# Wo projection emitted at the end of its own block, and activation scaling moved into the transposing matmul

### What is the reference?

```python
scores = q @ k.T * scale                       # 16 heads of 64, window +-128, token 0 global
out = softmax(where(mask, scores, -inf)) @ v
x = x + layernorm(out @ Wo.T)

def act_quant(x):                              # per row
    scale = 127.0 / clip(max(abs(x)), 1e-5)
    return clip(round(x * scale), -128, 127) / scale

hmid = silu(bitlinear(xn, w_gate)) * bitlinear(xn, w_up)     # inner size 4096
y = x + layernorm(bitlinear(hmid, w_down))     # bitlinear: act_quant(x) @ weight_quant(w).T
```

### Which lines change?

Two parts. In phase A the pending mechanism for Wo is gone: both halves are issued right after AOT is copied, at the end of the block that made it. In phase B uh and its two activations per tile are gone: VectorE writes a diagonal matrix of the row scales, which takes the identity's place in the transposing matmul, with Hb itself as the other operand; after it ScalarE makes two passes per group, first adding 1536 into an fp16 tile, then subtracting it into hqT.

```diff
-                if hh in (4, 9):
-                    self.flush_wo(1)
...
-        def wo_part(half):
-            if self.R == "t":
-                if half == 0:
-                    self.w("ePC", eaot[0])
-                    self.w("ePD", eaot[1])
-                    self.pfill(wopool, kfA)
-                last = None
+        if self.R == "t":
+            self.w("ePC", eaot[0])
+            self.w("ePD", eaot[1])
+            self.pfill(wopool, kfA)
+            last = None
+            for half in range(2):
                 for hcx in range(HC):
                     last = self.e.matmul(
                         wop[:, 512 * half:512 * (half + 1)],
                         h.AOT[:, 128 * hcx:128 * (hcx + 1)],
                         h.woT[:, H * hcx + 512 * half:H * hcx + 512 * (half + 1)],
                         start=(hcx == 0), stop=(hcx == HC - 1))
-                if half == 1:
-                    self.inc(last, "f" + wopool, 1)
-
-        self._wopend = [wo_part, 0]
+            self.inc(last, "f" + wopool, 1)
         return (i2, sl, kxr, wopool, kfA)
...
-            self.flush_wo(2)
             if g == 3:
                 self.a2_epi(pend)
...
             def _head0():
-                kvh = self.bdown_head_v(sg, 0)
-                hold["k0"] = self.bdown_head_s(sg, 0, kvh)
+                hold["k0"] = self.bdown_head_v(sg, 0)
                 self.down_tail()
...
-            def _head1():
-                hold["k1"] = self.bdown_head_s(sg, 1, kvh1)
-
-            self.bdown_body(sg, 0, SGT * sg, hold["k0"], headfn=_head1)
+            self.bdown_body(sg, 0, SGT * sg, hold["k0"])
...
+            t_ = SGT * sg + i
+            if t_ >= 2:
+                self.wcap(("uhq", t_ - 1))
+            i_ = v.tensor_scalar(h.diag[t_ % 2][:], h.Ib[:], st[:, 19:20],
+                                 None, ALU.mult)
             self.inc(i_, "vHmax", 1)
...
-    def bdown_head_s(self, sg, i, kvh):
...
-                c = slice(2048 * q, 2048 * (q + 1))
-                i_ = self.e.activation(h.uh[:, c], h.Hb[i][:, c],
-                                       AF.Identity, scale=st[:, 19:20],
-                                       bias=h.b1536[:])
...
             if self.R == "t":
-                self.w("sUh", ksu - 1 if icg < 4 else ksu)
+                if icg == 0:
+                    self.w("vHmax", ksu)
                 self.pfill(pool, kf)
...
                     last = self.e.matmul(ps[:, 128 * j:128 * (j + 1)],
-                                         h.uh[:, 128 * icj:128 * (icj + 1)],
-                                         h.I16[:], start=True, stop=True)
+                                         h.Hb[i][:, 128 * icj:128 * (icj + 1)],
+                                         h.diag[t_ % 2][:],
+                                         start=True, stop=True)
...
                 self.w("f" + pool, kf)
-                i_ = self.e.activation(h.hqT[(kvq - 1) % 4][:],
-                                       h.psum[pool][:], AF.Identity,
-                                       bias=h.cm1536[:])
+                self.e.activation(h.hqTm[:], h.psum[pool][:], AF.Identity,
+                                  bias=h.b1536[:])
+                i_ = self.e.activation(h.hqT[(kvq - 1) % 4][:], h.hqTm[:],
+                                       AF.Identity, bias=h.cm1536[:])
                 self.inc(i_, "e" + pool, 1)
...
-    h.uh = sbB("uh", [128, INNER], FP16)
+    h.diag = [sbB(f"diag{i}", [128, 128], BF16) for i in range(2)]
+    h.hqTm = sbB("hqTm", [128, 512], FP16)
```

More of the change, by code:

```diff
@@ L907, in phase_A @@
         self.slot_user = {}
-        self._wopend = None
         self._units = self.prep_units()
@@ L991, in phase_B @@
                 self.b_quant_chain(sg + 1)
-            def _head1():
-                hold["k1"] = self.bdown_head_s(sg, 1, kvh1)
-            self.bdown_body(sg, 0, SGT * sg, hold["k0"], headfn=_head1)
+            self.bdown_body(sg, 0, SGT * sg, hold["k0"])
             if sg + 1 < NSG:
                 self.b_quant_chain_b(sg + 1)
-            self.bdown_body(sg, 1, SGT * sg + 1, hold["k1"],
+            self.bdown_body(sg, 1, SGT * sg + 1, kvh1,
                             defer=(sg + 1 < NSG))
@@ L1220, in b_gate_up @@
                 if sg > 0 and icb == 0:
-                    self.w("sUh", SGT * (sg - 1) + i + 1)
+                    self.wcap(("uhq", SGT * (sg - 1) + i + 1))
                 st = h.statsC[i]
@@ L1269, in bdown_head_v @@
                             None, ALU.mult)
-            i_ = v.tensor_tensor(st[:, 21+o:22+o], st[:, 20+o:21+o],
-                                 h.dqb[2][:], ALU.mult)
+            v.tensor_tensor(st[:, 21+o:22+o], st[:, 20+o:21+o],
+                            h.dqb[2][:], ALU.mult)
+            t_ = SGT * sg + i
[3 more added lines that the diff above has]
+                                 None, ALU.mult)
             self.inc(i_, "vHmax", 1)
         return kvh
-    def bdown_head_s(self, sg, i, kvh):
[L1276 to L1285, removed]
-                c = slice(2048 * q, 2048 * (q + 1))
-                i_ = self.e.activation(h.uh[:, c], h.Hb[i][:, c],
-                                       AF.Identity, scale=st[:, 19:20],
-                                       bias=h.b1536[:])
-                self.inc(i_, "sUh", 1)
-            last = ksq
-        return last
     def bdown_body(self, sg, i, t_, ksu, headfn=None, defer=False):
@@ L1326, in bdown_body @@
                 self.emit_down(trrec[icg - 3], icg - 3, kfD, pooldown)
-        self.cap(("uhq", ksu // 2))
+        self.cap(("uhq", t_ + 1))
         if headfn is not None:
```

### What does the profiler show before the change?

How to read it: one execution, slowest core, us unless ns; L and a number is a source line. 1 busy time by engine, 2 the same in 40 slices (tenths; PEclk the granted TensorE clock), 3 DMA queues, 4 the chain that set the end, 5 groups by cost and what they waited for, 6 DMA issues and landing times. The chain is left out here.

```text
span 8165.0 us, 120379 instructions; the slowest of 8 cores (8048.8 to 8165.0 us)
## 1 busy us (share of the span) xinstructions
PE 5560.1 (68%) x34578; PEld 2983.1 (37%) x34578; DVE 3724.2 (46%) x8559; ACT 2567.9 (31%) x3840; POOL 91.9 (1%) x184
## 2 busy tenths in 40 slices
PE   3655575655755657665554878877887788778887
PEld 2333343332433334333232333333333333333333
DVE  4545545445454444444443444344444444444443
ACT  0223332223322233222341333233333333333333
POOL 1000000000000000000000000000000000000000
PEclk9766666665666656665556889788998899889988
DMA  3111111111111111111136223222322232223221
GB/s 101 31 47 46 34 37 28 36 40 50 35 39 32 36 42 30 32 32 48 47 96 188 73 78 96 84 77 88 96 84 82 83 96 84 87 79 95 84 92 62
DMA packets 450184, 536.24 MB, mean 66 GB/s; under 512 B 112672, under 2 KB 374816, under 8 KB 448544
## 3 DMA queue, kind: packets, MB, share of 16 engines
q1 hardware_dynamic: 407552, 427.86, 17.1%
q0 software_dynamic: 18432, 33.56, 2.7%
q10 hardware_dynamic: 23584, 67.12, 2.3%
HBM read 486.54 MB, written 75.50 MB: 69 GB/s over the span
## 5 line engine op out<-in xcount | busy, mean ns | idle before, releaser
L1417 PE MATMUL PA<-wd_sb,hqT 128*128 128x512 bf16 x4096 | 1060.5, 413 | 0.0
L71 ACT ACTIVATE Asb<-PC,cm 128x512 bf16<-128x512 f32 x608 | 417.7, 687 | 1288.6 <-PE PC L665 1259.1
L1417 PEld LDWEIGHTS PA<-wd_sb,hqT 128*128 128x128 bf16 x4096 | 419.8, 106 | 483.6 <-issue 150.4
L704 PE MATMUL PE<-Vt,Asb 128*128 128x65 bf16 x1920 | 174.5, 229 | 619.7 <-DVE Asb L71 613.9
L71 DVE TENSOR_TENSOR Asb<-Asb,M_MID 128x512 bf16<-128x512 bf16 x832 | 354.0, 426 | 506.1 <-ACT Asb L71 468.0
L1312 PE MATMUL PC<-I,uh 128*128 128x128 f16 x1024 | 119.1, 251 | 658.8 <-ACT hqT L71 657.2
L71 ACT ACTIVATE Asb<-PD,cm 128x512 bf16<-128x512 f32 x608 | 417.7, 687 | 397.9 <-PE PD L665 363.1
L1187 PE MATMUL PE<-wgsl,xqT 128*128 128x512 bf16 x2048 | 498.1, 387 | 42.1 <-DMA wd_sb<-wdTd 36.5
L1195 PE MATMUL PF<-wu_sb,xqT 128*128 128x512 bf16 x2048 | 494.1, 385 | 0.0
L1195 PE MATMUL PB<-wu_sb,xqT 128*128 128x512 bf16 x2048 | 492.6, 384 | 0.0
L1187 PE MATMUL PB<-wgsl,xqT 128*128 128x512 bf16 x2048 | 492.6, 384 | 0.0
(11 more groups left out here) (187 smaller groups left out, 8391.7 us busy)
## 6 DMA issues: line engine op xcount, KB each, us to landing
wgsl<-wgTd SPq DMA_DIRECT2D x256, 1024.0 KB, 5.4
wld<-wg SPq DMA_DIRECT2D x64, 512.0 KB, 4.2
wld<-wu SPq DMA_DIRECT2D x64, 512.0 KB, 4.1
wld<-wd SPq DMA_DIRECT2D x64, 512.0 KB, 4.4
y<-out_sb ACTq DMA_DIRECT2D x64, 512.0 KB, 2.8
xt<-x POOLq DMA_DIRECT2D x64, 256.0 KB, 4.9
xr<-x POOLq DMA_DIRECT2D x64, 256.0 KB, 4.4
x1d<-x1sl ACTq DMA_DIRECT2D x64, 256.0 KB, 2.0
```

Source lines behind the costliest of these rows:

```text
L71: instr = real(*a, **k)
L704: last = self.e.matmul(h.psum[pool][:, 0:65], h.Asb[:, acol:acol + 128], h.Vt[:, 1040 * kb + 65 * hh:1040 * kb + 65 * (hh + 1)], start=(ki ...
L1417: last = self.e.matmul(h.psum[pooldown][:, 512 * half:512 * (half + 1)], h.hqT[sl2][:, 128 * j:128 * (j + 1)], h.wd_sb[:, 1024 * icj + 512 ...
```

### What were the times without the change?

| | before |
|---|---|
| time, median of 2 runs | 8181.42 us (8091.82 to 8271.02) |
| profiled execution | 8166.8 us |
| its span, slowest core | 8165.0 us (cores 8048.8 to 8165.0) |
| PE busy | 5560.1 us (68%) |
| DVE busy | 3724.2 us (46%) |
| ACT busy | 2567.9 us (31%) |
| PE busy, 2200 to 3200 us (phase A) | 607.8 us of 1000, granted clock 0.63 |
| PE busy, 5400 to 6400 us (phase B) | 797.2 us of 1000, granted clock 0.90 |

### What was expected?

The attention heads were taken as one latency chain per block, delayed by Wo in TensorE's in-order queue. 8181 - 290 + 60 + 0 gave about 7950 us; predicted 7945 us, 8 in 10 between 7840 and 8095.

### Faster or slower?

The kernel now needs 2.6% less time.

| | before | after |
|---|---|---|
| time, median | 8190.82 us (8091.82 to 8292.35, 10 runs) | 7946.03 us (7848.37 to 8015.85, 11 runs) |
| ratio after / before | | 0.9738, 95% interval 0.968 to 0.9795 |
| attention half, start to first gate matmul | 4363.9 us (core 5) | 4160.2 us (core 3) |
| feed-forward half, from there to the end | 3704.3 us (core 5) | 3716.5 us (core 3) |

The change makes the kernel 2.6% faster. Single rows are of core 1 where no other core is named.

A forecast was written before the change was run, and what follows sets the result against it.

The forecast's parts named there:

- The price of one half in the heads: Attention heads: each deferred half of Wo costs 3.0 us; 48 blocks x 2 halves, 290 us removed.
- The price at the block's end: Behind the last head: Wo hidden in blocks that only sum weights, some 2 us in about 30 transposing blocks, 60 us back.
- The feed-forward half: From the first gate matmul to the end: 85 us less against 82 us more, comes out even.
- the removal of uh: Feed-forward half, first tile of a pair: without the two uh activations 32 x 2.66 = 85 us less.
- the second ScalarE pass: Feed-forward half: about 0.55 us per group, 0.64 us with gap, two groups before the first down matmul: 82 us more.
- The strongest other way: Block boundary: all 8.1 us of Wo serial against 6.0 won in heads, extra activations unpaid; about 8350 us.

### Why was the prediction right?

It forecast 7945 us, and 7946.03 us was measured. The mechanism was the right one: Wo is dear inside the heads and cheap behind them, and the feed-forward part wins nothing. That the number agrees to a microsecond is luck. The executions after scatter over 168 us, the 8181 us that the sum started from was the median of two executions 179 us apart, and several terms of the sum were off in ways that cancel.

**The main cause.** Half a Wo projection, eight matmuls of 3.6 us, stood in TensorE's queue twice in each of 48 blocks, ahead of the next head's scores, and ScalarE waited 3.93 us for those scores, against 0.63 us in an undisturbed head. In that head the half of Wo ran from 3007.11 us for 3.57 us, and the scores began as it ended:

```profile
3010.61 0.60 PE L665 MATMUL PD<-QTr,KT 64*128 64x128 bf16 x4
```

With Wo at the end of its own block, the heads of such a block fell from 28.1 to 22.4 us: 48 x 5.7 = 273 us. With this part of the change alone the kernel took 0.9662 of the time before (median 7853.06 us), with the feed-forward part alone 1.0016. The Trainium skill says of this order, in "PSUM — Partial Sum Buffer", section "Engine vs sequencer instructions", that matmuls start and complete in program order; the trace agrees, in that the scores issued behind Wo began only as it ended, at 3010.61 us. With Wo gone from there, ScalarE waits 0.65 to 0.82 us for the scores of heads in the middle of a block.

**The price of one half in the heads** was put at 3.0 us, 290 us in all: the 3.3 us by which ScalarE waited longer, less what neighbouring heads win back. It was 5.7 / 2 = 2.85 us, 273 us in all: a little of the delay was won back by the heads around it, a little more than assumed.

**The price at the block's end** was put at 2 us in some 30 blocks that transpose weights, 60 us in all. This is the step that failed. The forecast set 8.1 us (Wo at the 7.1 us of two halves in the heads, and 1 us of waiting for AOT) against TensorE's 5.95 us of idle time before the next scores, and charged the rest in full. Measured over the 48 stretches between blocks of a group, the price was about 0.4 us each as a mean over the eight cores (17.00 us before, 17.39 after), 19 us in all; with fourteen of the sixteen matmuls left out the stretch shrank by only 0.27 us, a mean of the same kind, while TensorE's busy time from 300 to 3900 us fell by 253 us on core 1. Two things make Wo cheaper there than charged. It ran faster: the sixteen matmuls in one run took 4.93 to 6.53 us over the 64 blocks of core 1, 5.8 us as a mean. And the next block waits for more than its scores. In one block of the trace after, where the sixteen took 4.99 us, TensorE still waited 1.04 us for ScalarE, which was held up by VectorE's statistics (a wait of 5.51 us); after that the first product with V waited 6.66 us for VectorE. In all 48 stretches VectorE does a piece of the weight preparation just before the next block's first mask, and as a median on core 1 the exp that this mask needs had ended 5.7 us before the mask began (5.9 us before the change). In 30 of the 48 it was over 3 us. This slack, which the forecast did not look for, fits what was measured; no run took the weight preparation out of the way to test it.

**The ends of the groups**, not in the forecast, hold the rest: there the dense projections of the next group follow. They averaged 81.4 us before (cores 4 to 7) and 82.6 us with Wo at the end of its block (eight cores of the kernel with one ScalarE pass, which has the attention half of the full change): 1.2 us at each of 15, 18 us. The stretches between blocks are 17.5 us in that kernel against 16.9 us, 26 us in all. So the account of the attention half closes on these cores: 273 us won, 26 and 18 us lost, 229 us in all, and the half went from an average of 4361 us to 4134 us, 227 us less. The forecast's 290 - 60 = 230 us came out because it took too much on both sides.

**The feed-forward half** was called even, 85 us won by the removal of uh against 82 us lost to the second ScalarE pass. It nearly is: with this part alone the half grew by about 11 us. Both terms were too small. With one pass instead of two (and so without the rounding) the half took 3605 us, against 3704 before and 3716 with the full change, so uh's removal won about 100 us and the second pass cost about 111 us. The second pass had been put at 0.55 us, a quarter of a pass over 2048 columns; it measured 0.722 us. A quarter of the pass over 2048 columns, which took 2.093 us, is 0.523 us: dividing a long pass by its columns loses a fixed part that each pass pays again. The Trainium skill gives such a fixed part, in "ScalarE: Activation LUTs", section "What ACT_TABLE_LOAD costs": 280 ns and 0.833 ns per column for a pass with a pointer bias. An estimate from that page is 707 ns for 512 columns; the trace's 722 ns agrees. For 2048 columns with two pointer operands, as uh's pass had, it comes to 2079 ns (93 ns for the second operand), and the trace's 2093 ns agrees as well.

**The strongest other way** that was named, Wo wholly serial at the block's end, is excluded by the kernel in which fourteen of Wo's sixteen matmuls are left out: had Wo been serial there, some 280 us would have gone with them (64 blocks at about 4.4 us, 14/16 of 4.99), and the fastest executions, 7834.17 and 7848.37 us, differ by 14 us.

### What carries over to other kernels?

Work that is put into another engine's waits is free only where nothing behind it in the same queue is needed soon. In a chain of short steps that go from engine to engine, eight matmuls of 3.6 us cost 2.85 us; at a point where the queue's owner waits for others in any case, sixteen cost about 0.4 us. So look in the timeline for the longest idle time that another engine ends, follow the chain behind it to what really sets the next start, and check with the work left out whether the end moves. And when a pass over data is split or added, price it by a row of its own size, not by a fraction of a longer one; where the consumer waits for the first few results, each added pass counted in full at every start here (two passes, 1.62 us for each of 64 tiles), whatever slack there is behind it.

### What had not been expected

The granted clock within Wo. Windows after, core 1: busy us and instruction counts of the engines, then the granted clock; the heads before the block's end, the first part of Wo, and the rest of it with the weight transposes:

```profile
2806.00:2820.00 14.00, 8.65 (x74) 5.20 (x72) 8.84 (x31) 7.47 (x12) 0.00 (x0) 0.50 0.01 1
2823.30:2826.00 2.70, 2.69 (x7) 1.03 (x8) 2.18 (x3) 0.00 (x0) 0.51 (x1) 0.50 0.06 23
2826.00:2829.20 3.20, 3.20 (x27) 1.76 (x24) 2.14 (x7) 0.30 (x2) 0.02 (x1) 0.98 0.73 149
```

Windows before, core 1: half of Wo within the heads, and the weight transposes at the block's end:

```profile
3007.10:3010.70 3.60, 3.60 (x11) 1.09 (x11) 0.96 (x4) 0.40 (x1) 0.00 (x0) 0.50 0.00 0
...
3032.90:3034.80 1.90, 1.87 (x16) 1.58 (x16) 1.25 (x3) 0.70 (x3) 0.00 (x0) 0.50 0.00 0
```

In these heads TensorE runs at the lower of its two levels, 1.2 GHz (0.50), and the eight matmuls of this half, 3.6 us, end there. The sixteen in a row are still running when the level rises to 2.4 GHz (0.98), and the transposes behind them run at it too. That is why Wo took 4.99 us in this block and not 7.1. The block is among the best: over the 64 blocks of core 1 the sixteen took 5.8 us as a mean, over the 96 halves before 3.47 us each.

The feed-forward half shows it as well. Before, in a pair on core 5, after TensorE's wait of 10.65 us two groups of down matmuls were slow:

```profile
6044.51 3.62 PE L1417 MATMUL PA<-wd_sb,hqT 128*128 128x512 bf16 x8
6047.93 0.63 PE L1312 MATMUL PC<-I,uh 128*128 128x128 f16 x4
6048.35 2.17 PE L1417 MATMUL PA<-wd_sb,hqT 128*128 128x512 bf16 x8
6050.35 0.39 PE L1312 MATMUL PD<-I,uh 128*128 128x128 f16 x4
6050.58 1.89 PE L1417 MATMUL PA<-wd_sb,hqT 128*128 128x512 bf16 x8
```

After the wait of 8.65 us in the full change only the first group was (3.41 us, the next 1.89 us).

The clock is also a likely source of what the waits alone don't explain. The stretch from a tile's first transposes to its first down matmul became 1.62 us shorter without the second pass, 104 us in 64 tiles, where 111 us were measured. The rest lies behind these stretches. With one pass (core 1) against two (core 3), the time from a second tile's first down matmul to the next pair's transposes fell from 74.74 to 74.10 us as a median, 20 us in sum, and that from a first tile's first down matmul to the second tile's transposes rose from 16.21 to 16.69 us, 13 us in sum. The granted clock in them went the same way: from 0.975 to 0.984, and from 0.906 to 0.884. Likewise uh's removal alone made the stretch of the first tile 2.55 us shorter, 82 us in 32 pairs, where about 100 us were measured, and most of the rest is in the same time before the next pair (cores 4, 5 and 7 before: 74.32 to 74.34 us, 74.10 with one pass; 13 to 21 us in sum). That the clock is the cause was not tested by itself.
